# Cross attention on one Trainium2 core: the product with V moved behind the score matmuls of steps 6 and 14, its row sums directly behind it

**Profile.** How to read it: one execution, slowest core, us unless ns; L and a number is a source line. 1 busy time by engine, 2 the same in 40 slices (tenths; PEclk the granted TensorE clock), 3 DMA queues, 4 the chain that set the end, 5 groups by cost and what they waited for, 6 DMA issues and landing times.

```text
span 2617.5 us, 50236 instructions
## 1 busy us (share of the span) xinstructions
PE 2578.0 (98%) x18696; PEld 2133.6 (82%) x18696; DVE 1694.1 (65%) x3399; ACT 1126.6 (43%) x2192; POOL 1275.6 (49%) x1426
## 2 busy tenths in 40 slices
PE   8999999999999999999999999999899999999999
PEld 6688888888788888888888888887678888888887
DVE  6677777777757777777777777776764444444442
ACT  4354454444535555555555555554552221212111
POOL 1445455454436777777777777775421121220230
PEclk9999999999899999999999999999899999999999
DMA  8454545555454444444444444434521111111110
GB/s 225 128 136 125 135 120 130 129 129 132 137 148 111 115 115 112 113 114 112 117 114 116 119 113 115 121 90 102 153 94 45 37 44 34 45 49 37 45 53 17
DMA packets 193045, 269.89 MB, mean 103 GB/s; under 512 B 34788, under 2 KB 112612, under 8 KB 192788
## 3 DMA queue, kind: packets, MB, share of 16 engines
q1 hardware_dynamic: 187116, 254.16, 36.9%
q0 software_dynamic: 3264, 7.92, 0.9%
q10 hardware_dynamic: 2424, 4.61, 0.7%
HBM read 111.11 MB, written 36.77 MB: 56 GB/s over the span
## 4 chain that ended last, share of the span: by engine, by line
PE 69%; DVE 1%; issue 0%; DMA 0%; ACT 0%; SPq 0%; DVEq 0%; ACTq 0%
PE late_tr_ps L1793 7%; PE late_sc_ps L1779 7%; PE late_or_ps L1806 5%; PE late_even_ps L72 5%; PE late_sc_ps L72 5%; PE late_even_ps L73 5%; PE late_even_ps L74 5%; PE late_sc_ps L74 5%; PE late_sc_ps L73 5%; PE late_odd_ps L72 3%; PE late_odd_ps L74 3%; PE late_odd_ps L73 3%; PE late_tr_ps L74 2%; PE late_tr_ps L72 2%; PE late_tr_ps L73 2%; PE late_odd_ps L1740 1%
## 5 line engine op out<-in xcount | busy, mean ns | idle before, releaser
L2138 ACT ACTIVATE cross_prT<-late_tr_ps 125x448 f32<-125x448 f32 x759 | 403.0, 544 | 273.5 <-PE late_tr_ps L1793 264.6
L1965 DVE TENSOR_REDUCE cross_parts<-late_sc_ps 112x1 f32<-112x500 f32 x512 | 335.5, 663 | 221.8 <-PE late_sc_ps L1779 220.7
L2211 POOL TENSOR_TENSOR cross_part<-cross_prT 125x448 f32<-125x448 f32 x232 | 271.2, 1169 | 214.6 <-ACT cross_prT L2138 176.9
L1295 POOL TENSOR_TENSOR self_psum<-self_prT 112x224 f32<-112x224 f32 x256 | 179.0, 699 | 328.3 <-ACT self_prT L1160 319.5
L1793 PE MATMUL late_tr_ps<-cross_qst,cross_kst 98*125 98x224 f32 x1536 | 309.5, 284 | 5.4 <-ACT cross_prT L2138 4.4
L1793 PEld LDWEIGHTS late_tr_ps<-cross_qst,cross_kst 98*125 98x125 f32 x1536 | 255.3, 188 | 55.8 <-ACT cross_prT L2138 16.5
L2613 ACT ACTIVATE mlp_hv<-late_sc_ps,mlp_b 128x512 f32<-128x512 f32 x112 | 77.0, 687 | 511.5 <-PE late_sc_ps L74 497.1
L2213 POOL TENSOR_TENSOR cross_part<-cross_part,cross_prT 125x448 f32<-125x448 f32 x232 | 268.5, 1157 | 18.2
L1779 PE MATMUL late_sc_ps<-cross_kst,cross_qst 96*112 96x500 f32 (+1 forms) x1024 | 262.2, 337 | 5.2 <-PEq L99 3.3
L2527 DVE CAST mlp_hT_h<-mlp_hv 128x512 fp32r<-128x512 f32 x112 | 55.9, 499 | 301.8 <-ACT mlp_hv L2613 301.8
L1160 ACT ACTIVATE self_prT<-self_st_ps 112x448 f32<-112x448 f32 x256 | 138.4, 541 | 167.6 <-PE self_st_ps L628 166.4
(11 more groups left out here) (343 smaller groups left out, 6870.9 us busy)
## 6 DMA issues: line engine op xcount, KB each, us to landing
cross_kst<-cross_nat_h SPq DMA_DIRECT2D x508, 93.8 KB, 2.2
cross_kst<-cross_nat_l SPq DMA_DIRECT2D x254, 93.8 KB, 2.2
cross_qst<-qc SPq DMA_DIRECT2D x192, 112.0 KB, 2.5
cross_c_in<-in_context SPq DMA_DIRECT2D x78, 224.0 KB
self_kst<-self_nat_h SPq DMA_DIRECT2D x128, 112.0 KB, 2.3
self_qst<-self_natq_h SPq DMA_DIRECT2D x128, 112.0 KB, 3.0
self_x_in<-in_x SPq DMA_DIRECT2D x16, 448.0 KB, 3.8
self_kst<-self_nat_l SPq DMA_DIRECT2D x64, 112.0 KB, 2.2
```

What stands on the lines that cost most here:

```text
L1295: pool.tensor_tensor(psum[:, j], prT[:, j, 0], prT[:, j, 1], ALU.add).then_inc(p_summed, 1)
L1965: dve.tensor_reduce(parts[:, g % 2, j, u, 0:1], sc_ps[u][0:QN, 0:SHALF[0]], AX_X, ALU.max, negate=True).then_inc(maxed, 1)
L2138: act.activation(probabilities(b, h)[:, 2 * c:2 * c + 2], bank(h, c)[0:SN, 0:2 * N].rearrange("p (k t) -> p k t", k=2), ACT.Exp).then_inc( ...
L2211: pool.tensor_tensor(part[:], prT[:, j, 0:2], prT[:, j, 2:4], ALU.add).then_inc(pre_summed, 1)
```

**Old kernel.**

- time, median of 3 runs: 2614.72 us (2613.72 to 2615.62)
- profiled execution: its own time, span: 2619.34 us, 2617.5 us
- mean granted TensorE clock: 0.991
- TensorE busy: 2578.0 us, 98%
- VectorE busy: 1694.1 us, 65%
- GpSimd busy: 1275.6 us, 49%
- ScalarE busy: 1126.6 us, 43%

**Reference program.**

```python
q_c = _ln(x) @ W_qc + b_qc
kv_c = _ln(context) @ W_kvc + b_kvc
k_c, v_c = jnp.split(kv_c, 2, axis=-1)
...
c_attn_w = jax.nn.softmax(jnp.einsum('bhqd,bhsd->bhqs', q_c, k_c) * scale, axis=-1)
c_attn_out = jnp.einsum('bhqs,bhsd->bhqd', c_attn_w, v_c)
c_attn_out = c_attn_out.transpose(0, 2, 1, 3).reshape(B, N, H)
c_attn_out = c_attn_out @ W_cproj + b_cproj
x = x + c_attn_out
```

**Modification.** The product with V of the groups that fall to steps 6 and 14 is issued at the end of the step, as in steps 2 and 10, and their row sums directly behind it instead of at the end of steps 7 and 15. VectorE's reciprocal and normalization of these groups (`divided`) move one step earlier. The last batch and everything else stay as they are.

```diff
@@ divided (which groups VectorE inverts and normalizes in a step)
-            if (step < NH and ((h - back) % NH not in PV_EARLY or step >= 0)) == (back == lag - 1):
+            if (step < NH) == (back == lag - 1):
                 found += late_group(b, h - back, att, prv)
@@ TensorE's body of a step
                 for o, l in late(b, h, att, prv):
                     score_t(o, l, 0)
-                for o, g in late_group(b, h, att, prv) if h in PV_EARLY and steady else ():
-                    pv(o, g)
                 for f, o in fill_at(b, h, "c") if h in PV_EARLY else ():
                     fill_(o, f)
...
                     if f in TILE_EARLY:
                         fill_(o, f)
-                for o, g in late_group(b, h, att, prv) if h not in PV_EARLY and steady else ():
+                for o, g in late_group(b, h, att, prv) if steady else ():
                     pv(o, g)
-                    sums(o, g)
-                for o, g in late_group(b, h - 1, att, prv) if h - 1 in PV_EARLY and steady else ():
                     sums(o, g)
```

**Forecast.** The prediction took TensorE, busy for 98% of the span, to bound the kernel. Losses of 17 us in steps 6 and 10 us in steps 14, net of 7 us saved, gave +27 us and 2640 us, range 2626 to 2652.

**After the run.** Change in run time: +1.1%.

| | before | after |
|---|---|---|
| time, median | 2614.64 us (2613.72 to 2615.62, 4 runs) | 2645.68 us (2644.38 to 2646.43, 4 runs) |
| ratio | | 1.0111, 95% interval 1.0099 to 1.0123 |
| profiled execution: its own time, span | 2619.34, 2617.5 us | 2646.43, 2644.6 us |
| mean granted TensorE clock | 0.991 | 0.992 |
| TensorE busy | 2578.0 us | 2586.8 us |

The change makes the kernel 31.0 us slower by the medians and 27.1 us by the spans of the two profiled executions. The profiled execution of the kernel before took 4.7 us more than its own median, so only the 27.1 us can be placed in the traces.

A forecast was written before the change was run, and what follows sets the result against it.

The forecast's parts named there:

- the steps 6: Step 6 of each batch: 1.3 us lost in 13 batches, 0.3 in the last one, 17 us, net of the saving.
- the steps 14: Step 14 of each batch: 0.6 us lost in 15 batches, put at 10 us, net of the saving.
- Wait for the exponentials: Steps 6 and 14: the product starts only after the first exponential, near 1215.7 us in step 6, 1253.6 in step 14.
- Wait for GpSimd in step 6: Step 6: row sums need GpSimd's sum of the group's last head, ready only at 1218.86 us, so run from 1219.0.
- Saving: Steps 6 and 14: product and row sums together save changes between matmul kinds, 0.24 us per group, 7 us in 29.
- Reciprocal off the path: VectorE's reciprocal moves one step earlier into steps that are longer, so it costs nothing.
- The way to the other side: Steps 6 and 14: ScalarE and GpSimd run ahead, neither wait appears, only saved changes count: 2608 us; chance of faster 0.05.

**Why the prediction was right, term by term.**

The main cause: in this kernel TensorE is the limit, and steps 6 and 14 of each batch have no projection between their short score matmuls. The product with V, 2.3 us of matmuls whose last input, an exponential of the step before, is just ready when they start, had filled that place. Moved to the end of the step, with the row sums directly behind it, it leaves two waits open. In step 14 TensorE stands for about 0.7 us until ScalarE's first exponential has freed the bank of the third chunk of transposed scores; in step 6 it comes to the row sums 0.84 us too early for GpSimd's partial sum. The kernel went from 2614.6 to 2645.7 us, ratio 1.0111 (1.0099 to 1.0123).

The steady part repeats so exactly that the loss can be read from two stretches: from the row sums of step 2 to those of step 10, which holds step 6, and from there to the next step 2, which holds step 14. The first went from 33.62 to 34.84 us, in the last steady batch from 33.19 to 33.56, 16.3 us in 14 batches; the second from 37.08 to 37.75 us, 10.2 us in 15.

- **Direction and size.** Forecast was 2640 us, 25.3 us over the kernel before, in a range of 2626 to 2652. Its terms were 17 us for the steps 6 and 10 us for the steps 14; the latter was 0.6 us in 15 batches, which is 9, and the sum of 27 would have given 2641.7 us. Measured are 31.0 us by the medians and 27.1 us by the two traces, 16.3 and 10.2 us of them in the two kinds of step. The rounding up and the rounding down are small beside the range.
- **Step 6, event by event.** The forecast took ScalarE's and GpSimd's times from the trace before and put TensorE's new order against them. Counted from the opening of step 6 it had the first exponential end at 1.19 us, GpSimd's sum at 5.19, the row sums at 5.3 and step 7 at 5.9. Measured are 1.18, 5.21, 5.27 and 5.78 us. So the mechanism was right there, and not only the total.
- **Wait for the exponentials.** The forecast had it in both steps, from the end of the first exponential. With the product late but the row sums left a step later, the kernel lost 0.68 us per step 6 and 0.78 us per step 14, 21.2 us over 14 and 15 steps. In step 14 nearly all of it is the wait: the third chunk starts 0.92 us after the score ahead of it instead of 0.23. Moving one 0.8 us activation of ScalarE from the end of step 13 to the end of step 14, with TensorE's order untouched, took the stretch with step 14 from 37.75 to 37.03 us; it was 37.08 before the change. Here the cause is shown by taking it away. In step 6 the same gap grew by 0.34 us only; the other half of the 0.68 is not isolated.
- **Wait for GpSimd in step 6.** The forecast read it from the trace: GpSimd has an inverse deviation (1.1 us) and a store (0.6 us) ahead of the sum of the group's last head. Reordering GpSimd's queue alone took the stretch with step 6 from 34.84 to 34.00 us: 0.84 us in 13 batches, 10.9 us. In the 14th, which has no inverse deviation, the loss was 0.37 us, forecast 0.3.
- **In step 6 the two waits lie side by side.** With the product put back early and only the row sums directly at the end of the step, the stretch with step 6 stayed at 34.84 us: TensorE merely waited longer for GpSimd. So in the changed kernel GpSimd sets the length of step 6, as the forecast had it, and the late product costs something there only once GpSimd's queue is reordered: 34.00 us against 33.62, net of what the row sums save.
- **Saving.** The forecast was 0.24 us per group, 7 us in all, for fewer changes between kinds of matmul. One such change shows in the trace before: from the scores to the row sums it is 0.55 us, from the same scores to a chunk 0.45 or 0.46. Measured for the row sums directly behind the product: 0.30 us in step 6 and 0.11 in step 14, 5.9 us in 29 groups. The size differed by place; the sum hardly changed. In step 14 about as much shows without the product beside the row sums (with the product left early and only the row sums moved the stretch was 0.09 us shorter than before), so there it seems to come from where the row sums stand and not from their neighbour.
- **The sum.** 21.2 and 10.9 less 5.9 are 26.2 us; the trace has 26.5 in the periodic part. This is no independent check, as each term is the difference between two neighbours in one row of kernels that leads from before to after.
- **Reciprocal off the path.** Right: with the reciprocal still a step early, but the product back in its old place, step 14 lost nothing.
- **The way to the other side** was that ScalarE and GpSimd run ahead and neither wait appears. They didn't: their input is TensorE's own last matmuls, and in step 6 the exponentials ran back to back behind an eviction while TensorE waited for them.
- **What is left after both reorderings.** With TensorE's order as changed, GpSimd's store and inverse deviation behind its partial sum in step 5, and ScalarE's last normalization a step later, the kernel took 2624.4 us, 1.0032 times the kernel before (1.0022 to 1.0042). It is 7.8 us over where the changed kernel was 31.0 us over, so about three quarters of the loss are undone without touching TensorE. A view held before the last run was that in step 6 only ScalarE's first exponential is left. It was too simple: with K's eviction moved behind that exponential the stretch fell by 0.09 us and not by 0.3, since VectorE's row maxima became the next wait, and the kernel stayed 5.0 us above before where under 2 was expected.
- **Not forecast.** 1.4 us in the last batch's own plan, which the change doesn't touch, and the 4 us by which medians and profiles differ. No run isolates either; the last batch took anything from 88.5 to 90.8 us in the eight traces.

The Trainium skill says in "Trainium Kernel Development and Optimization", section "Performance Expectations", that matmul busy time is a bad metric of how near a kernel is to its roofline, because matmuls are pipelined. This trace agrees: TensorE's busy time rose from 2578.0 to 2586.8 us with the same 18696 matmuls, and its share stayed 98% while the kernel lost 27 us. The Trainium skill's "Perfetto Trace Analysis", section "Optimizing Scalar/DVE Operations", has the case of a ScalarE or VectorE that isn't saturated but causes bubbles on other engines, and advises shorter instructions. The case is this one, at 43% busy ScalarE; in step 14 another order in its queue was enough (37.75 to 37.03 us), and shorter instructions weren't tried.

**What to carry to other kernels.**

A long run of matmuls whose inputs are ready is cover: put it where the short, dependent ones stand alone, and not where the order of the code looks neat. Before moving it, read in the queues of the other engines what stands ahead of the result that TensorE will now meet earlier; the engine may be 43% busy and still be late by 0.7 us in that place. If a move exposes a wait, reordering the late engine's queue can win back most of the loss without moving the matmuls back, but the next engine may be only 0.1 to 0.2 us behind.

**What was not expected.**

- A wait can hide another's cost: putting the product alone back won the whole loss of step 14 and nothing in step 6 (34.84 us with it and without), where GpSimd set the time.
- The row sums directly behind the product save 0.30 us in step 6 but 0.11 us in step 14 (34.30 to 34.00 us, 37.86 to 37.75 us). Where the row sums stand, and what they stand beside, sets the cost; one price for each change of matmul kind is too simple.
- GpSimd's and ScalarE's queues reordered together gave stretches as short as each alone (34.02 us with step 6 and 37.05 us with step 14, against 34.00 and 37.03), so the waits of steps 6 and 14 don't reach each other over the long steps between them.
- Code that is the same in all kernels began its first row sums between 807.71 and 813.84 us: a spread of 6 us, ahead of the part that was changed. Effects of a few microseconds are better read from the periodic stretches than from the whole time.
